# Causal attention: the mask as a TensorE product added to the scores, in place of POOL's selects on the probabilities

### What does this kernel compute?

```python
q = q * cos + _rotate_half(q) * sin
k = k * cos + _rotate_half(k) * sin
scale = HEAD_DIM ** (-0.5)
scores = jnp.einsum('bhqd,bhkd->bhqk', q, k) * scale
causal = jnp.triu(jnp.ones((S, S), bool), k=1)
scores = jnp.where(causal, -jnp.inf, scores)
attn = jax.nn.softmax(scores, axis=-1)
out = jnp.einsum('bhqk,bhkd->bhqd', attn, v)
```

### Which lines change?

The constant tile of biases goes, and the scaled identity comes. `shut_b` is -1e30 times the identity and `before_b` is 1 where the column is greater than the row. In the pieces the product is now `shut_b` by `before_b`. In the scores of a diagonal step each head gets a second product over its first 128 queries, `before_b` by `shut_b`, added in PSUM ahead of the exponential. POOL's selects in attention and the values' wait for them go; POOL keeps its selects in the linear layer. The gathers that POOL starts in attention now wait for the values of the step before.

```diff
-        CSTB = sb("CSTB", [P, 5, P], BF16)
+        CSTB = sb("CSTB", [P, 4, P], BF16)
...
-        eye_b, bias_b, before_b, ones_b, lane_b = (CSTB[:, i, :] for i in range(5))
+        shut_b, before_b, ones_b, lane_b = (CSTB[:, i, :] for i in range(4))
...
                         if causal:
-                            last = nc.tensor.matmul(PS[:, bank, (m + 1) * n - P:(m + 1) * n], eye_b, bias_b,
+                            last = nc.tensor.matmul(PS[:, bank, (m + 1) * n - P:(m + 1) * n], shut_b, before_b,
                                                     start=False, stop=True)
...
+                diagonal = kt >= 4 * qb
                 for m in range(2):
                     last = nc.tensor.matmul(PS[:, 2 * pair + m, 0:n], KS[:, 4 * g + 2 * pair + m, tile(kt)],
                                             QS[:, 2 * g + pair, qb * HALF + q0:(qb + 1) * HALF],
-                                            start=True, stop=True)
+                                            start=True, stop=not diagonal)
+                    if diagonal:
+                        last = nc.tensor.matmul(PS[:, 2 * pair + m, 0:P], before_b, shut_b, start=False, stop=True)
                 last.then_inc(st_full, 1)
...
                 pe.wait_ge(exp_done, b * 2 * ATT + 2 * at + 2)
-                if kt >= 4 * qb:
-                    pe.wait_ge(p_masked, b * 2 * causal_steps(ATT - 1) + 2 * causal_steps(at))
...
             def attend(b):
                 for at in range(ATT):
-                    qb, kt, _, _ = STEPS[at % NS]
-                    if kt >= 4 * qb:
-                        for pair in range(2):
-                            wait_then(exp_done, b * 2 * ATT + 2 * at + pair + 1)
-                            causal(probs[:, at % 2, 2 * pair:2 * pair + 2, 0:P], 2, p_masked)
                     if 0 < b < B - 1 and at in A_SLOTS:
+                        wait_then(pv_done, b * ATT + at)
                         load_slots(b - 1, [A_SLOTS.index(at)])
                     if b == B - 1 and A_LAST <= at < A_LAST + TILES:
+                        wait_then(pv_done, b * ATT + at)
                         load_slots(B - 2, [at - A_LAST])
...
-        "consts_b": np.stack([np.eye(P), causal, np.triu(np.ones((P, P)), 1), np.ones((P, P)),
+        "consts_b": np.stack([-1e30 * np.eye(P), np.triu(np.ones((P, P)), 1), np.ones((P, P)),
```

More of the change, by code:

```diff
@@ L279, in block_program @@
         max_loaded = [sem(f"max_loaded_{g}") for g in range(G)]
-        st_full, exp_done, p_masked, pv_done = sem("st_full"), sem("exp_done"), sem("p_masked"), sem("pv_done")
+        st_full, exp_done, pv_done = sem("st_full"), sem("exp_done"), sem("pv_done")
         router_full, router_read, gap_ready, gap_exp = (sem("router_full"), sem("router_read"), sem("gap_ready"),
@@ L363, in finished_half @@
             return 8 + 2 * (at // NS) + STEPS[at % NS][0]
-        def causal_steps(at):
-            return sum(STEPS[a % NS][1] >= 4 * STEPS[a % NS][0] for a in range(at + 1))
         @block.sync
@@ L1795 @@
     ], axis=1)
-    causal = np.where(np.arange(P)[None, :] <= np.arange(P)[:, None], 0.0, -1e30)
     arrays = {
```

### Where does the old version spend its time?

One profiled execution on the slowest core, in us unless ns is written; L12 is line 12 of the kernel. 1 busy time (PEld: TensorE's weight loads), 2 busy tenths in 40 slices (PEclk: granted clock), 3 DMA queues, 4 the chain that ended last, 5 costly groups with the idle time before them and its releaser, 6 DMA issues.

```text
span 1208.5 us, 24536 instructions
## 1 busy us (share of the span) xinstructions
PE 999.8 (83%) x8420; PEld 583.0 (48%) x8488; DVE 822.0 (68%) x1933; ACT 588.2 (49%) x984; POOL 408.9 (34%) x594
## 2 busy tenths in 40 slices
PE   4865799988656999889988899889888899898892
PEld 1542233335532333357774333357774333287892
DVE  6335978765779787755778787753778787046774
ACT  1432065666320656755442556665442556755561
POOL 3330011225310114255531114255531353223771
PEclk8786899999868999999999999999999999989996
DMA  3503231143032000331250000331250010031422
GB/s 111 162 2 90 72 121 62 66 141 102 8 101 65 13 4 18 103 109 27 54 155 15 20 3 16 100 102 36 56 153 18 13 30 16 11 92 59 121 69 83
DMA packets 66142, 78.50 MB, mean 65 GB/s; under 512 B 12694, under 2 KB 47766, under 8 KB 65766
## 3 DMA queue, kind: packets, MB, share of 16 engines
q1 hardware_dynamic: 60134, 64.86, 18.8%
q0 software_dynamic: 5888, 12.07, 4.1%
HBM read 52.12 MB, written 27.92 MB: 66 GB/s over the span
## 4 chain that ended last, share of the span: by engine, by line
PE 47%; DVE 27%; issue 7%; ACT 7%; DVEq 4%; POOL 4%; DMA 3%; SPq 1%; POOLq 0%; ACTq 0%
DVE MXP L1448 9%; PE PS L816 9%; PE PS L799 7%; PE PS L741 6%; PE PS L861 5%; ACT WORK L1053 4%; PE PS L640 3%; PE PS L623 2%; PE PS L660 2%; PE PS L870 2%; PE PS L647 2%; DVE WORK L1709 1%; PE PS L668 1%; PE PS L744 1%; POOL out_rows L1185 1%
## 5 line engine op out<-in xcount | busy, mean ns | idle before, releaser
L1053 ACT ACTIVATE WORK<-PS 128x1024 f32<-128x1024 f32 (+3 forms) x384 | 292.1, 813 | 278.0 <-PE PS L799 277.1
L1448 DVE TENSOR_REDUCE MXP<-PS 128x1 f32<-128x512 f32 (+3 forms) x608 | 360.9, 656 | 57.9 <-PE PS L741 21.8
L1145 POOL TENSOR_SCALAR_AFFINE_SELECT WORK<-WORK 128x256 f32<-128x256 f32 (+1 forms) x384 | 189.2, 501 | 577.7 <-ACT WORK L1053 477.6
L741 PE MATMUL PS<-KS,QS 128*128 128x512 bf16 (+3 forms) x726 | 218.2, 339 | 44.2 <-DVE MXP L1448 30.5
L799 PE MATMUL PS<-QS,KS 128*128 128x512 bf16 (+3 forms) x742 | 174.5, 329 | 15.1 <-ACT WORK L1053 9.9
L816 PE MATMUL PS<-WORK,VS 128*9 128x512 f32 (+3 forms) x1536 | 161.3, 492 | 7.8 <-POOL WORK L1145 6.9
L741 PEld LDWEIGHTS PS<-KS,QS 128*128 128x128 bf16 x768 | 75.3, 99 | 187.5 <-DVE MXP L1448 143.2
L1185 POOL DMA_INDIRECT out_rows<-WORK,SCATTER x92 | 94.8, 1031 | 118.6 <-ACT WORK L1083 107.6
L799 PEld LDWEIGHTS PS<-QS,KS 128*128 128x128 bf16 x768 | 64.9, 98 | 91.5 <-ACT WORK L1053 45.9
L744 PE MATMUL PS<-CSTB 128*128 128x128 bf16 x512 | 102.3, 227 | 3.0 <-DVE MXP L1448 1.9
L1018 ACT COPY WORK<-PS 128x512 f32<-128x512 f32 x128 | 74.3, 589 | 49.1 <-PE PS L623 49.0
(11 more groups left out here) (218 smaller groups left out, 1386.0 us busy)
## 6 DMA issues: line engine op xcount, KB each, us to landing
q_parts<-PARTS SPq DMA_DIRECT2D x48, 128.0 KB, 2.3
QS<-q_parts SPq DMA_DIRECT2D x64, 96.0 KB
KS<-k_parts SPq DMA_DIRECT2D x64, 96.0 KB
QS<-q_parts SPq DMA_DIRECT2D x64, 64.0 KB
KS<-k_parts SPq DMA_DIRECT2D x64, 64.0 KB
k_parts<-PARTS SPq DMA_DIRECT2D x24, 128.0 KB, 2.5
KS<-out_rows SPq DMA_DIRECT2D x6, 512.0 KB, 6.0
XT<-in_x_cols SPq DMA_DIRECT2D x4, 512.0 KB, 3.6
```

What stands on the lines that cost most here:

```text
L741: last = nc.tensor.matmul(PS[:, bank, m * n:(m + 1) * n], QS[:, 2 * g + j // 2, tile(qt)], KS[:, 4 * g + j, k0:k0 + n], start=True, stop=n ...
L1053: nc.scalar.activation(probs[:, at % 2, 2 * pair:2 * pair + 2, 0:n], PS[:, 2 * pair:2 * pair + 2, 0:n], ACT.Exp, scale=SCALE).then_inc(exp ...
L1145: pool.affine_select(out=v, in_=v, compare_op=ALU.is_ge, fill=0.0, base=0, pattern=[[0, heads], [1, P]], channel_multiplier=-1).then_inc(d ...
L1448: nc.vector.tensor_reduce(MXP[:, slot, heads[0]:heads[0] + len(heads), qt], src, AX.X, ALU.max).then_inc(ring_read, 1)
```

### How fast was the old version?

| | |
|---|---|
| median of 3 runs | 1210.38 us (1208.54 to 1210.39) |
| profiled execution | 1210.21 us, span 1208.5 us |
| mean granted TensorE clock | 0.928 |
| PE busy | 999.8 us (83%), 8420 instructions |
| PE weight loads | 583.0 us (48%) |
| DVE (VectorE) busy | 822.0 us (68%) |
| ACT (ScalarE) busy | 588.2 us (49%) |
| POOL (GpSimd) busy | 408.9 us (34%) |

### What happened to the run time?

The kernel needs nearly the same time, 0.46% more.

The kernel after takes 1213.3 us (median of 12 runs) against 1208.3 us for the kernel before beside it: ratio 1.0046, 95% interval 1.0034 to 1.0057, so about 5.6 us slower. The two profiled executions stand only 1.5 us apart in span (1208.5 and 1210.0 us), because the kernel before was granted less clock in its own (0.928 of full speed, against 0.940), mostly outside attention: the stretches outside attention took 719.9 us before and 715.5 us after.

What follows compares the result with a forecast made beforehand. The prediction took attention to be bound by TensorE and VectorE together. Early products 9.5 us plus late products 10 minus selects 7 gave about +12.5 us, 1223 us, 8 times in 10 between 1211 and 1234.

Steps and rivals of the forecast that it cites:

- TensorE bounds attention: In attention, one core is bound by TensorE and VectorE together; 80% of the second attention's chain lies on TensorE's four lines.
- A product advances TensorE by 0.06 us: Diagonal steps' scores: each added 128-column product, pipelined, costs TensorE 0.06 us, not 227 ns; 512 make 31 us.
- The late steps: The other 12 diagonal steps of each batch, after its first 34 steps: little to hide behind, counted as 10 us.
- The early steps: Diagonal steps in each batch's first 34: 19 us of products, about half absorbed by waits for VectorE, leaving 9 to 10.
- The selects give back 7 us: Removing POOL's 256 selects in attention saves only what TensorE waited for before the values, 6.9 us.
- The reductions on VectorE aren't stretched by POOL's work: Attention's 512-wide reductions average 684 ns, longest of all 694, so removing POOL's selects frees nothing on VectorE.
- 20 of the 32 diagonal steps: Diagonal steps of each batch placed in the first 34 of its 48 steps, where reductions are interleaved.

### Why the time rose, and by less than half of the forecast

The main cause: 512 mask products were put on TensorE, which is the limit of attention, and cost 15.0 us there (1213.3 us with them; 1197.8 us with no products and no selects, which leaves the mask on the probabilities out; the difference is taken from the ratios 1.0046 and 0.9922 to the kernel before, 1208.1 us). The selects on POOL that they replace had cost only 9.4 us (0.9922). 15.0 - 9.4 = 5.6 us slower.

The traces say the same inside attention. Lengths from the first exponential to the last output's copy, summed over the four attentions, us:

| kernel | first 34 steps | from step 34 on | together |
|---|---|---|---|
| before (selects) | 358.6 | 130.1 | 488.7 |
| after (products) | 368.8 | 125.8 | 494.6 |
| products and selects both | 370.4 | 131.6 | 502.0 |
| neither | 355.9 | 122.6 | 478.5 |
| products from step 34 on alone | 356.0 | 125.8 | 481.8 |
| products before step 34 alone | 369.0 | 122.7 | 491.7 |

The products add 12.9 us in the first 34 steps (of 19.4 us of TensorE time there) and 3.2 us from step 34 on (of 8.8), and taking the selects away had saved 10.2: 16.1 - 10.2 = 5.9 us.

The forecast was 1223 us, +12.5 us, with a range from 1211 to 1234. The measured 1213.3 lies inside it and on the forecast side, but the change is less than half of the one forecast. That the time fell inside the range owes something to luck, because the two errors on the products ran opposite ways. Point by point:

- TensorE bounds attention, so products on it make the kernel slower: right. The direction came from that, and from setting the time that TensorE waited for POOL, not POOL's 107.8 us of busy time, against it.
- A product advances TensorE by 0.06 us, not by the 227 ns of its row: right. In the kernel after, score and mask products of 128 columns, with weights changed each time, start 0.055 us apart at a granted clock of 1.00 (2.4 GHz), so 512 of them are 28 us and not the 31 of the forecast's sum. The Trainium skill, TensorE: Matmul & The Clock Gate, section "Wait — 56ns, not 53.3ns?", has 55.6 ns from start to start for 128 columns, and the trace agrees. The Trainium skill, TensorE: Matmul & The Clock Gate, section "Back-to-back issue gap", gives about 81 ns for sustained pairs of a weight load and a product of 128 columns; 512 of those would have been an estimated 41 us. The two figures differ, and for this kernel the measured 0.055 us decides.
- The late steps, from 34 on, have little to hide behind and pay 10 us: wrong, and the step that failed. With products in the late steps alone the kernel took 1200.97 us against 1197.8 with none at all, +2.4 us by ratios, 3.2 us by the lengths of the four attentions from step 34 on, of 8.8 us of products. Steps 32 to 46 carry the next sequence's projections, and the projection of step 40 waits for VectorE to finish the ones before. In the second attention its wait shrank from 1.54 to 0.84 us and took the loss of steps 34 to 40 (0.7 us for 1.3 us of products) back. The 16 products behind it, 0.9 us, were paid with 0.7. The last attention has no projections and paid 1.16 of 2.2 us; TensorE's wait for exponentials fell there by 0.4 us, and where the rest went isn't shown. The trace before gave a sign of it. Between 492 and 503 us, around step 40 of the second attention, it has:

```profile
PE PS L599 <- DVEq L1302: 1.8, 1, 1.8
```

  The first and the third attention have the same wait, 1.8 us each.
- The early steps pay half of theirs, 9.5 us: too low. Products in the early steps alone put 13.5 us on the kernel (1211.90 against 1197.8). Of 4.8 us of products in the second attention's first 34 steps 3.0 were paid. The half had been set beside weight loads that waited for reductions, 31.1 us in the third attention. But TensorE itself was idle for little of that: with neither products nor selects it was at work in 85.52 of 89.41 us of that attention's first 34 steps, and in 85.78 of 90.10 us of the second's. Nor did the products fill what was free: in the second attention the idle time only went from 4.3 to 3.8 us. The other 1.3 us of the products shows in no wait; busy time counts the pipelined length of products, so it can hide room that this trace doesn't show.
- The selects give back 7 us: too low by a quarter, since their removal was worth 9.4 us (7.2 to 11.6). The 6.9 us were the idle time credited to POOL on the values' products, 6.0 of them from step 34 on. In the attentions 7.4 us were saved from step 34 on and 2.7 before it; about 1 us of that is a lower clock which the kernel before was granted in the first attention (0.95). A part of the difference is seen at the end of each attention, where the chain is exponential, two selects, last values, copy. Lines below show it for the second attention, kernel before and kernel after.

```profile
518.15 0.59 ACT L988 COPY OCOPY<-PS 128x512 f32<-128x512 f32 x1 [1.34 <-PE PS L816]
```

```profile
519.80 0.58 ACT L985 COPY OCOPY<-PS 128x512 f32<-128x512 f32 x1 [0.53 <-PE PS L813]
```

  ScalarE waits 1.34 us for the last values before and 0.53 after: 0.8 us less here and 0.7 in each of the other three attentions. The values' row had shown 0.64 of the 0.8 as a wait for POOL, so this end accounts for a few tenths of a us in all; which waits hold the rest isn't shown.

- The reductions on VectorE aren't stretched by POOL's work, so its going frees nothing there: right, 684 ns before and 683 after.

By the forecast's terms: the late steps were 7.6 us too dear (10 against 2.4), the early ones 4.0 too cheap (9.5 against 13.5), and the selects 2.4 too cheap (7 against 9.4). -7.6 + 4.0 - 2.4 = -6.0, of the 6.9 us between 12.5 and 5.6; the other 0.9 us is that the two parts of the products, each measured alone, come to 15.9 us and together to 15.0, within the spread of the runs. The forecast also counted 20 of the 32 diagonal steps of a sequence ahead of step 34, and it is 22.

What stays open: with products and selects both, the kernel took 1225.77 us, +17.4 us (14.7 to 19.9) over the kernel before, while the products cost 15.0 us where the selects are gone. The intervals allow them to be the same, and inside attention the order is the other way round: 13.3 us next to the selects, 16.1 without them. With both, the values waited 3.8 us for POOL and not 6.9, which is about that difference. The rest of the 17.4 us lies outside attention and goes with a lower granted clock (mean of the runs 0.927, before 0.930). The kernel after was granted a mean of 0.933. Among the 17 runs of the kernel before, 0.01 of clock goes with about 3.5 us, so by an estimate from these runs 1 us of the products' price may have been given back by the clock; that the products raise it isn't shown. The later start of POOL's gathers, which is part of the change, is in all the experiments and was never measured alone.

### What carries over to other kernels?

Price work added to a busy engine by the spacing of starts, and then ask stage by stage what that engine waits for next. A stage whose later transfer, projection or copy waits for another engine can give the work back at that wait, even when the steps themselves look full; a stage in which the engine is at work 95% of the time paid 3.0 of 4.8 us here, although its weight loads waited for over 20 us. Work taken from an idle engine is worth what others waited for it and the length that it adds to the chain at the end of each stage, which can be more than the idle time credited to it.

### What did the runs show of the hardware?

A bf16 product of 128 columns that accumulates on the one before, with its own 128x128 weights loaded for it, starts 0.055 us after it at a granted clock of 1.00, although its row says 221 ns and its weight load 0.10 us. POOL's selects of 128x256 elements beside VectorE's reductions from PSUM didn't change the reductions' time (684 and 683 ns).
